# Routing scores by ScalarE's sigmoid in place of its exponential and VectorE's bound, addition and reciprocal

## What was changed

ScalarE's activation on the logits' bank becomes a sigmoid. Its output is the score itself, so the bound with the addition of 1 and the reciprocal go, and so does the separate buffer of the scores with its clearing at the start; the scores now stay in the buffer that held the exponentials.

```
-EXP_MAX = 3.0e38
...
-        el = lg
+        el = score = lg
         taken_by = lg[:, 0:2, :].rearrange("p s e -> p (s e)")
-        score = sb("score", [P, S, NE])
...
-        rest = e1 = sb("rest", [P, S, NE])
+        rest = sb("rest", [P, S, NE])
...
-            g.memset(score[:, :, :], 0.0)
...
                 dve.wait_ge(el_ready, r + 1)
-                c.link(v.tensor_scalar(e1[:, :, :], el[:, :, :], EXP_MAX, 1.0, ALU.min, ALU.add))
-                c.link(v.reciprocal(score[:, :, :], e1[:, :, :]))
                 c.link(v.tensor_tensor(choice[:, :, :, :].rearrange("p s g k -> p s (g k)"), score[:, :, :],
                                        gbias[:, :].unsqueeze(1).to_broadcast([P, S, NE]), ALU.add))
...
             def sigmoid(r):
                 act.wait_ge(lg_ps, r + 1)
-                a_.activation(el[:, :, :].rearrange("p s e -> p (s e)"), bank[logits_bank(r)][:, 0:S * NE], ACT.Exp,
-                              scale=-1.0).then_inc(el_ready, 1)
+                a_.activation(el[:, :, :].rearrange("p s e -> p (s e)"), bank[logits_bank(r)][:, 0:S * NE], ACT.Sigmoid)\
+                    .then_inc(el_ready, 1)
```

## What the kernel has to compute

```
def _route(x, gate_w, gate_bias):
    logits = x @ gate_w.T
    scores = jax.nn.sigmoid(logits)
    scores_for_choice = scores + gate_bias[None, :]
    grp = scores_for_choice.reshape(T, NG, E // NG)
    group_scores = jnp.sum(jax.lax.top_k(grp, 2)[0], axis=-1)
    _, gidx = jax.lax.top_k(group_scores, TOPK_GROUP)
    ...
    _, topk_idx = jax.lax.top_k(masked, TOP_K)
    topk_w = jnp.take_along_axis(scores, topk_idx, axis=1)
    topk_w = topk_w / (jnp.sum(topk_w, axis=-1, keepdims=True) + 1e-20)
    ...
out = routed + shared        # per expert: silu(x @ gw.T) * (x @ uw.T) @ dw.T
```

## Baseline

| what | us |
|---|---|
| median of three runs | 518.93 |
| the profiled execution, its own time | 520.83 |
| its span | 518.8 |
| PE busy | 428.2 (83%) |
| DVE busy | 364.6 (70%) |
| POOL busy | 296.0 (57%) |
| ACT busy | 271.8 (52%) |
| DVE reciprocal of the scores, x4 | 1.75 each |
| DVE addition of the expert bias, x4 | 0.42 each |
| ACT exponential of the logits, x4 | 0.38 each |

### Profiler output for the unedited kernel

The page is one execution under the profiler, slowest core; times in us unless marked ns, Lnnn a source line. Parts: engine busy times, 40 slices in busy tenths (PEclk is TensorE's granted clock), DMA queues, the critical chain, the costliest instruction groups (busy, mean ns, idle before and its releaser), DMA issues.

```text
span 518.8 us, 12144 instructions
## 1 busy us (share of the span) xinstructions
PE 428.2 (83%) x3688; PEld 349.6 (67%) x3689; DVE 364.6 (70%) x1011; ACT 271.8 (52%) x499; POOL 296.0 (57%) x364
## 2 busy tenths in 40 slices
PE   4495899899989797585445679999999999999992
PEld 2232854793668356565324679999999999999651
DVE  5887446595869888974782882799866666667765
ACT  4783447466656474013313446887765666656320
POOL 8830212023120067777767777777777777777775
PEclk9699579858995699565865899999999999999997
DMA  7238939858895119759956346777777777774423
GB/s 192 50 142 201 243 106 317 155 103 294 285 235 118 40 37 236 145 136 261 335 136 233 96 139 194 229 232 227 224 231 227 233 225 228 232 225 153 152 72 96
DMA packets 107996, 96.20 MB, mean 185 GB/s; under 512 B 34482, under 2 KB 82866, under 8 KB 107954
## 3 DMA queue, kind: packets, MB, share of 16 engines
q1 hardware_dynamic: 94290, 61.95, 45.2%
q0 software_dynamic: 12800, 33.57, 19.8%
q10 hardware_dynamic: 864, 0.14, 0.2%
HBM read 44.25 MB, written 51.38 MB: 184 GB/s over the span
## 4 chain that ended last, share of the span: by engine, by line
PE 60%; DVE 20%; DMA 8%; ACT 7%; issue 3%; SPq 1%; ACTq 0%; DVEq 0%
PE bank L661 15%; PE bank L681 11%; PE bank L642 5%; PE bank L672 5%; PE bank L1778 4%; DMA yin<-y_rows 2%; PE bank L1762 2%; PE bank L1763 2%; PE bank L1820 2%; PE bank L1856 2%; PE bank L1766 2%; PE bank L1765 2%; DMA y_rows<-mix 2%; PE bank L1846 1%; PE bank L1758 1%
## 5 line engine op out<-in xcount | busy, mean ns | idle before, releaser
L107 POOL DMA_INDIRECT slot_rows<-xn,rows x128 | 126.1, 985 | 71.6 <-issue 39.7
L434 POOL DMA_INDIRECT vbd<-slot_rows,rows x128 | 124.4, 972 | 39.0 <-issue 29.6
L661 PE MATMUL bank<-wall,amp 128*128 x512 | 90.7, 322 | 6.9 <-DVE sh_hid L527 4.2
L661 PEld LDWEIGHTS bank<-wall,amp 128*128 128x128 f32 x512 | 79.2, 196 | 8.0 <-issue 7.8
L939 POOL DMA_DIRECT2D slot_rows<-pos_rw x32 | 17.3, 548 | 90.9 <-ACT wall L1555 56.5
L681 PE MATMUL bank<-wall,amp 88*128 x512 | 68.3, 276 | 0.5 <-DVE qs L533 0.5
L527 DVE TENSOR_TENSOR sh_hid<-ex,bank 128x176 f32<-128x176 f32 x128 | 42.4, 336 | 33.8 <-ACT ex L453 27.1
L681 PEld LDWEIGHTS bank<-wall,amp 88*128 88x128 f32 x512 | 62.9, 193 | 1.3 <-issue 1.2
L444 ACT ACTIVATE amp<-bank 128x512 f32<-128x512 f32 x64 | 38.1, 596 | 32.5 <-PE bank L642 32.5
L453 ACT ACTIVATE ex<-bank 128x176 f32<-128x176 f32 x128 | 40.6, 318 | 23.6 <-PE bank L661 23.1
L1778 PEld LDWEIGHTS bank<-qs,kbd 128*32 128x32 f32 x1024 | 46.0, 203 | 7.9 <-DMA kbd<-k_strips 5.3
(11 more groups left out here) (278 smaller groups left out, 732.0 us busy)
## 6 DMA issues: line engine op xcount, KB each, us to landing
slot_rows<-pos_rw POOLq DMA_DIRECT2D x32, 512.0 KB, 5.6
kbd<-slot_rows SPq DMA_DIRECT2D x64, 256.0 KB
slot_rows<-qs SPq DMA_DIRECT2D x64, 256.0 KB
wall<-in_wpack SPq DMA_DIRECT2D x22, 256.0 KB
q_strips<-wall SPq DMA_DIRECT2D x16, 256.0 KB, 3.1
qs<-q_strips SPq DMA_DIRECT2D x16, 256.0 KB
k_strips<-wall SPq DMA_DIRECT2D x8, 256.0 KB
kbd<-k_strips SPq DMA_DIRECT2D x16, 128.0 KB
```

What stands on the lines that cost most here:

```text
L107: g.indirect_dma_start(out=slots_d[m // 2][:, :], out_offset=at_k, in_=xn2[:, i, :], in_offset=None)\
L434: nc.gpsimd.indirect_dma_start(out=back[:, m % BACK, :], out_offset=None, in_=slots_d[q // 2][:, :], in_offset=at_k).then_inc(here, 16)
L661: ins = t.matmul(bank[bk + n // 2][:, n % 2 * 2 * NI:(n % 2 + 1) * 2 * NI], slot_xT[:, r4 % 2, n * P:(n + 1) * P], up_cols[:, :, bass.ds(a ...
```

## Expected

The prediction took GpSimd's train of 256 indirect transfers to set the end: 1.6 us from an earlier first scatter plus 0.81 and 1.30 from closed gaps made 3.7 us, so 515.2 us, range 512.8 to 518.0.

## Timing with the edit

Faster: a run takes 1.2% less time than it did.

The kernel with the sigmoid takes 513.05 us (median of four runs, 511.89 to 515.39) against 519.2 us before (four runs, 517.37 to 520.43): ratio 0.9879, 95% interval 0.9842 to 0.9915, so 4.4 to 8.2 us less. Its profiled execution is one of the quickest: 511.89 us, span 510.0. That of before took 520.83, span 518.8. The two traces therefore differ by more (8.8 us) than the medians (6.15).

What follows compares the result with a forecast made beforehand.

Steps and rivals of the forecast that it cites:

- GpSimd sets the end: From first scatter to last gather its 256 transfers follow 0.30 us apart; TensorE's last tiles end some 8 us earlier.
- both gaps would close: In GpSimd's train, chunks 1 and 2 get row numbers 2.1 and about 1.5 us earlier, closing 0.81 and 1.30 us.
- chunk 0 would bring the first scatter forward by only 1.6 us: VectorE loses 2.1 us in chunk 0 but waits for ScalarE's magnitudes until 146.0 in place of 147.6.
- ScalarE's table loads stay as they were: The 1.28 us load before the exponential stays as one for the sigmoid; the activation costs the same.
- the case that was feared: Sigmoid's table lacks magnitudes' or squares' functions: two more 1.28 us loads in chunk 0, scatter 1.0 us later, gaps stay, 520 us.

## Afterwards

### Why the prediction was partly right: GpSimd's train sets the end, but chunk 0 was worth twice what was forecast

The main cause: the end is set by GpSimd, whose 128 scatters and 128 gathers (indirect transfers) follow each other with only 0.30 us between them once the first chunk's row numbers are there. The change takes 2.1 us of VectorE's work (bound 0.29, reciprocal 1.75) out of the way to those numbers. The first scatter came 36.8 us after chunk 0's activation in place of 39.8, and two later gaps of 0.81 and 1.30 us in the train closed. With the old work put back in chunk 0 alone the kernel took 518.1 us, nearly the 518.86 of before in the same comparison; with it back twice over in chunk 3 alone, 514.16.

- **That GpSimd sets the end, and TensorE's chain through the expert steps only follows: right.** 4.2 us of dead work among the first expert steps cost nothing (514.16 us). 8.4 us in chunk 1 cost about what was left after the 2.9 us by which its row numbers had been early: 5.17 us at chunk 1 beyond the usual 0.30, with 1.00 more at chunk 2, and 520.2 us. The chain of waits gives TensorE 60% of the span before, though TensorE's last matmuls end at 508.4 us, 8 us ahead of the last gather's landing at 516.35.
- **That both gaps would close, 0.81 and 1.30 us: right in the trace.** After the change each is the usual 0.30. From the first scatter to the span's end it is 331.5 us without gaps and 334.5 with both. The second gap was read as lateness of chunk 2's row numbers, and only 0.25 us of it was: before the change they were ready at 268.80, GpSimd would have begun at 268.55, and the first transfer started at 269.85. The three other traces with a gap there agree (0.23 to 0.24 us late, 1.00 lost); what fills the rest is open. In the medians this part is not resolved: with the gaps closed but chunk 0's work back the kernel took 518.1, with all the work back 517.94, each known to some 1.5 us.
- **That chunk 0 would bring the first scatter forward by only 1.6 us, because VectorE then waits for ScalarE's magnitudes: wrong, it was 3.0.** The wait is there (0.63 us), and VectorE's next work did start 1.53 us earlier, as worked out. The step that failed is to carry this difference unchanged to the first scatter. Two things on the way grew shorter, and neither had been forecast. ScalarE's squares took 1.48 us in place of 2.10. In each of five traces without chunk 0's old work it is 1.48, and in three with it 1.97 to 2.10. The circuits' matmuls (eight on TensorE, between VectorE's work on the squares and the row numbers) ran at TensorE's full clock, 1.06 us in place of 1.94: TensorE stood idle for 0.88 us ahead of them and no longer for 3.30. In the three traces with chunk 0's old work the idle time is 3.1 to 3.5 us and the matmuls always take 1.94; in four of the five without it the idle time is 0.88 to 1.52 us and they take 1.06 or 1.07. In the fifth the granted clock was 0.50 already in an idle time of 1.07 us, the matmuls took 1.94, and the first scatter came 38.07 us after the activation in place of about 36.9. From the circuits' start to the first scatter it is 9.44 us in the four traces with circuits of 1.06 or 1.07 us and 10.31 or 10.32 in the four with circuits of 1.94. So some 2 us of chunk 0's gain is there each time, and about 0.9 hangs on the clock. That the shorter idle time is what kept the clock is read from these traces; no run changed it alone.
- **That ScalarE's table loads stay as they were: nearly right.** The load before the sigmoid lasts 1.28 us like the exponential's, and no load was added in chunk 0's chain, so the case that was feared (two more loads there, 520 us) did not come. The Trainium skill, ScalarE: Activation LUTs, section "Table sets: the hidden batching unit", says that cheap functions such as abs and copy are in every set as filler; the trace agrees, as the magnitudes at 142.61 us follow the sigmoid without a load. One load was overlooked: the last chunk's attention had found the exponential's table still loaded from the scores, and now has to load it, at 219.44 us. It is hidden, as its activation at 224.42 waits 3.70 us for VectorE anyway:

```profile
219.44 1.28 ACT L1586 ACT_TABLE_LOAD   x1
224.42 1.70 ACT L1586 ACTIVATE ex<-dm,coef 128x256 f32<-128x256 f32 x4 [3.70 <-DVE dm L1135]
```

- **The size.** The forecast was 3.7 us (1.6 + 0.81 + 1.30), the measured gain 6.15, between 4.4 and 8.2. With 3.0 in place of 1.6 the sum is 5.1. That 513.05 us still lay in the forecast's range (512.8 to 518.0) is owed to the width of the range. The further 2.8 us by which the two traces differ lie before chunk 0's logits, where VectorE lost nothing. In eight traces of eight kernels that point lies between 141.8 and 144.6 us. The clearing of a buffer on GpSimd (0.31 us), which the change also removed, is a possible cause. With it put back the kernel took 514.89 us against the changed kernel's 513.05, and with all of VectorE's old work but no clearing 517.94 against 518.86 before: 1.8 and 0.9 us, neither resolved. The two traces with the clearing are the latest of the eight there (144.47 and 144.56), but in them VectorE was already 2.06 us (clearing put back) and 0.62 us (before the change) behind the changed kernel's trace when the clearing began, at 9.95 and 10.00 us; of the 2.70 and 2.79 us of delay at the logits this part is not its doing. What, if anything, the clearing is worth stays open. So does what slowed the squares: in the three traces with chunk 0's old work the DMA engines moved 352 to 361 GB/s while they ran, in the five others 64 to 102, but this was not tried by itself.

### What to carry to other kernels

Look for an engine that runs a long train of equal transfers without a pause: the time then moves with the first one's start and with the gaps inside, and everything else is worth only what it does to those. A saved wait is carried through the stretch behind it with its own changes: see which engines stand idle there for how long, since a shorter idle time went with TensorE's full clock here in four traces of five, worth 0.9 us. Dead work put back in one place at a time shows which of several equal savings counts. Several times over in one place it shows the slack there: 8.4 us of it opened a gap of 5.5 us where 2.9 us of slack had been read from the trace.

### What the runs showed of the hardware

- VectorE's reciprocal of 128 x 256 takes 1.75 us, over four times an addition of that size (0.42); ScalarE's sigmoid of the same tile takes 0.38, like its exponential.
- GpSimd's indirect transfers mostly run at 1.27 us each, start to start; the mean over the train, without the two long gaps, is 1.28 us before and after. Single ones last longer: up to 1.61 us among the scatters and 2.05 among the gathers of before, against the usual 0.97.
- TensorE's granted clock stood at 0.97 (full is 2.4 GHz) while it was idle for 3.30 us before the change, and at 0.57 over the work that followed; after an idle time of 0.88 us the work still had 1.00.
- A ScalarE table load runs ahead of its activation's wait: the load at 219.44 was over by 220.72, 3.70 us before its activation could start.
